# Seven items routed into expert slots, the eighth run densely through all experts

## The diff under test

Items are routed in four groups, (0,1), (2,3), (4,5) and (6). Item 7 gets the router's weights alone and goes densely through all experts, each token's product multiplied by its weight (zero for experts not chosen). Expert and dense steps become chains of the weave. Weights of experts 0 to 3 are loaded into the first attention's weight buffers after its last use; those of 4 to 7 as before, in two DMAs. Rows have a buffer for each expert and are scaled in place, by halves. The closing sums are pipelined, the normalising goes to ScalarE. In the weave, heads past the attention's end are put at 0.52 a gap instead of 1.0, and up to two at a time. `LAST_UNITS` of 999 lies past the last unit, 131.

```diff
+LAST_UNITS = 999
+M_LAG = 2
+DENSE_LAG = 2
+DENSE_START = 16
-LATE = {"PE": {"out": -0.5, "av": 0.5, "xT": 0.5, "ot": 0.5}, ...
+LATE = {"PE": {"out": -0.5, "av": 0.5, "xT": 0.5, "ot": 0.5, "x1": -0.5, "eo": -1}, ... "ACT": {..., "er": 0.5}
+GROUPS = ((0, 1), (2, 3), (4, 5), (6,), (7,))
+ROUTED = 4
+EARLY = NE // 2
-    tuple(("send", k, t) for k in range(TOP) for t in range(PT))
+    tuple(("send", k, t) for t in range(PT) for k in range(TOP))
+def expert_steps():
+    steps = [("er", 0)]
+    for e in range(NE):
+        steps += [("er", e + 1)] * (e + 1 < NE) + [("eh", e, f) for f in range(FC)]
+        steps += [("eo", e - 1, c) for c in range(CC // 2)] * (e > 0)
+    return steps + [("eo", NE - 1, c) for c in range(CC // 2)]
+def dense_steps(p):
+    steps = []
+    for e in range(NE):
+        steps += [("dh", p, e, h) for h in range(2)] + [("do", p, e - 1)] * (e > 0)
+    return steps + [("do", p, NE - 1), ("end", p, "sum"), ("end", p, "norm")]
+ENDS = ((0, "sum"), (1, "sum"), (0, "norm"), (2, "sum"), (1, "norm"), (3, "sum"), (2, "norm"), (3, "norm"))
...
-        if b % 2:
-            chain([("m", b // 2, what) for what in M_STEPS],
-                  lambda b=b: all(since(("xT", ("x1", b - n)), STEP_LAG) for n in (0, 1)))
+    for p, items in enumerate(GROUPS):
+        chain([("m", p, what) for what in (wanted if p < ROUTED else WEIGHED)],
+              lambda p=p, items=items: all(since(("xT", ("x1", b)), STEP_LAG) for b in items) and
+              (p == 0 or ("m", p - 1, "into" if p < ROUTED else "weights") in done))
+    chain([("early",)], lambda: since(("out", 0, BATCH - 1), EARLY_LAG))
+    chain([("experts",)], lambda: ("out",) + ATT[-1] in done)
+    chain(expert_steps() + [("back",)] + [("end", q, what) for q, what in ENDS], lambda: ("experts",) in done and
+          since(("m", ROUTED - 1, ("send", TOP - 1, NT * len(GROUPS[ROUTED - 1]) - 1)), EXPERT_LAG))
+    for p in range(ROUTED, len(GROUPS)):
+        chain(dense_steps(p), lambda p=p: since(("m", p, "weights"), DENSE_START) and ("experts",) in done and
+              (p == ROUTED or ("do", p - 1, NE - 1) in done))
...
-        rate = 1.0 if late else FIRST_PER_GAP if unit < FIRST_UNITS else HEADS_PER_GAP
-        credit = [min(c + rate, 1.5) for c in credit]
-        if p2 and credit[1] >= 1 and since(("nm", p2[0][0]), MAX_LAG):
+        rate = LAST_PER_GAP if unit >= LAST_UNITS else FIRST_PER_GAP if unit < FIRST_UNITS else HEADS_PER_GAP
+        credit = [min(c + rate, 2.5) for c in credit]
+        while p2 and credit[1] >= 1 and since(("nm", p2[0][0]), MAX_LAG):
...
-        rows = part_of(hostS, P, 0, [NROWS, CC, ROW])
-        ysc = part_of(hostP, P, 0, [2, CC * D])
+        rows = part_of(hostX, P, at, [NE, CC, ROW])
...
+                elif what == "early":
+                    sync.wait_ge(*G.filled(("y", ("a0", BATCH - 1))))
+                    for e in range(EARLY):
+                        sync.dma_start(w1e[e], dram["m_w1"][e]).then_inc(*s_we[0].inc("w"))
+                        sync.dma_start(w2e[e], dram["m_w2"][e].rearrange("(c p) h -> p c h", p=P)).then_inc(*s_we[0].inc("w"))
...
+            def weigh_rows(e, half):
+                key = ("ye", e, half)
+                cs = slice(CC // 2 * half, CC // 2 * half + CC // 2)
+                dve.wait_ge(*G.filled(key))
+                v.tensor_tensor(out=rows[:, e, cs, 0:D],
+                                in0=G.bank(key)[:, 0:CC // 2 * D].rearrange("p (c d) -> p c d", c=CC // 2),
+                                in1=rows[:, e, cs, D:D + 1].to_broadcast([P, CC // 2, D]),
+                                op=ALU.mult).then_inc(*G.empties(key))
...
+            def dense_hidden(p, e, h):
...
+                for f in range(2):
+                    at = (2 * h + f) * P
+                    ins = t_.matmul(out_[:, f * SEQ:(f + 1) * SEQ], w1e[e][:, at:at + P], xT[:, b], start=True, stop=True)
+            def dense_out(p, e):
...
+                for t in range(NT):
+                    for f in range(FC):
+                        ins = t_.matmul(out_[:, t * D:(t + 1) * D], hidd[(NE * i + e) % 2][:, f, halves[t]], w2e[e][:, f],
+                                        start=(f == 0), stop=(f == FC - 1))
```

More of the change, by code:

```diff
@@ L40 @@
 NOWHERE = 1 << 20
-NROWS = 4
 PT = 2 * NT
@@ L162 @@
 FIRST_UNITS = 20
+LAST_UNITS = 999
+LAST_PER_GAP = 2.0
+LAST_LAG = 1
+M_LAG = 2
+DENSE_LAG = 2
+DENSE_START = 16
 STORE_LAG = 2
@@ L245, in weave @@
               lambda b=b: since(("ot", NG * JOBS.index(("last", b)) + NG - 1), STEP_LAG))
-        if b % 2:
-            chain([("m", b // 2, what) for what in M_STEPS],
-                  lambda b=b: all(since(("xT", ("x1", b - n)), STEP_LAG) for n in (0, 1)))
+    for p, items in enumerate(GROUPS):
+        wanted = [what for what in M_STEPS if len(what) != 3 or what[0] != "send" or what[2] < NT * len(items)]
+        chain([("m", p, what) for what in (wanted if p < ROUTED else WEIGHED)],
[8 more added lines that the diff above has]
+              (p == ROUTED or ("do", p - 1, NE - 1) in done))
     for n, (k, b) in enumerate(JOBS):
@@ L294, in weave @@
             items, ready, last = one
-            lag = 1 if items[0][0] == "fill" else {"high": 1, "mid": 1}.get(items[0][-1], STEP_LAG)
+            lag = 1 if items[0][0] in ("fill", "er", "eh", "eo") else DENSE_LAG if items[0][0] in ("dh", "do") else \
+                LAST_LAG if unit >= LAST_UNITS else M_LAG if items[0][0] == "m" and items[0][1] < ROUTED - 1 else \
+                1 if items[0][0] == "m" else {"high": 1, "mid": 1}.get(items[0][-1], STEP_LAG)
             if now < last + lag or (last < 0 and not ready()):
@@ L431, in build @@
         earlier = sb("earlier", [P, P], BF16)
-        half = sb("half", [P, 2])
+        half = sb("half", [P, PT])
         sbias = sb("sbias", [D, 1])
@@ L531, in build @@
         slot_i = sb("slot_i", [P, PT, TOP], U32)
-        w1e = part_of(hostX, P, 0, [NE, FF])
-        w2e = part_of(hostX, P, NE * FF, [NE, FC, D])
-        c_sb = [part_of(hostX, P, k * TOKENS, [BATCH * NT, D]) for k in range(TOP)]
-        rows = part_of(hostS, P, 0, [NROWS, CC, ROW])
-        xTe = part_of(hostS, P, NROWS * CC * ROW, [2, CAPACITY])
-        hid = part_of(hostS, P, NROWS * CC * ROW + 2 * CAPACITY, [2, FC, CAPACITY])
-        ysc = part_of(hostP, P, 0, [2, CC * D])
+        LATER = NE - EARLY
+        dead = [t[:].rearrange("p c d -> p (c d)") if len(t.shape) == 3 else t[:] for t in (a0_wq, a0_wk, a0_wv, a0_wo)]
+        w1l = part_of(hostX, P, 0, [LATER, FF])
+        w2l = part_of(hostX, P, LATER * FF, [LATER, FC, D])
+        w1e = [t[:, 0:FF] for t in dead] + [w1l[:, e] for e in range(LATER)]
+        w2e = [t[:, FF:2 * FF].rearrange("p (c h) -> p c h", c=FC) for t in dead] + [w2l[:, e] for e in range(LATER)]
+        at = 2 * LATER * FF
+        rows = part_of(hostX, P, at, [NE, CC, ROW])
+        xTe = part_of(hostX, P, at + NE * CC * ROW, [2, CAPACITY])
+        a1_wof = a1_wo[:].rearrange("p c d -> p (c d)")
+        hid = [[t[:, h * CAPACITY:(h + 1) * CAPACITY] for t in pair for h in range(2)]
+               for pair in ((a1_wq[:], a1_wk[:]), (a1_wv[:], a1_wof))]
+        ydense = [t[:, 0:NT * D].rearrange("p (t d) -> p t d", t=NT) for t in (f_wih, f_whh)]
+        ends = lg[:].rearrange("p t a n -> p (t a n)")
+        estats = part_of(ends, P, 0, [BATCH * NT, 6])
+        emv = part_of(ends, P, 96, [BATCH * NT, 2])
+        eve, erstd, eshift = [part_of(ends, P, 128 + 16 * k, [BATCH * NT]) for k in range(3)]
+        ROUTED_TILES = NT * sum(len(items) for items in GROUPS[:ROUTED])
+        c_sb = [part_of(hostS, P, k * ROUTED_TILES * D, [ROUTED_TILES, D]) for k in range(TOP)]
+        hidd = [part_of(hostS, P, TOP * ROUTED_TILES * D, [FC, SEQ]), rope[:]]
         banks = ctx.enter_context(nc.psum_tensor("banks", [P, 8, 512], F32))
@@ L567, in build @@
         s_out = signal("y_stored", 16)
[L568 to L571, removed]
+        s_rows = [signal(f"expert_rows_loaded{b}", 16) for b in range(NE)]
+        s_back = signal("expert_outputs_sent", 16)
+        s_we = [signal(f"expert_weights_loaded{e}", 16) for e in range(2)]
+        s_part = [signal(f"expert_sums_loaded{g}", 16) for g in range(ROUTED)]
         slots_d = nc.dram_tensor("slots_d", (SLOTROWS, ROW), F32, kind="Internal").ap()
@@ L589, in rope_of, with tiles_of, count, at_of @@
             return NC * b + c
+        def tiles_of(p):
+            return slice(NT * GROUPS[p][0], NT * GROUPS[p][-1] + NT)
+        def count(p):
+            return NT * len(GROUPS[p])
+        def at_of(p):
+            return 0 if p < ROUTED else NT * (p - ROUTED + 1)
         def tiles(b):
@@ L685, in _ @@
[L685 to L702, removed]
+                elif what == "early":
[3 more added lines that the diff above has]
+                        sync.dma_start(w2e[e], dram["m_w2"][e].rearrange("(c p) h -> p c h", p=P)).then_inc(*s_we[0].inc("w"))
+                elif what == "experts":
```

(210 more changed lines are left out.)

138 lines of the change are left out of this document (43 added, 95 removed).

## The program it belongs to

```python
xf = x.reshape(-1, hs)                                    # 2048 tokens x 128
capacity = int(CAPACITY_FACTOR * TOP_K * T / E)           # 2 * 2048 / 8 = 512
scores = softmax(xf @ w_router)
expert_weights, top_experts = top_k(scores, 2)
# an expert takes its tokens in order; those past its 512 slots are dropped
xb = zeros(E * capacity + 1, hs).at[slot].set(xf[src])[:-1].reshape(E, capacity, hs)
h = gelu(einsum('ech,ehf->ecf', xb, w1))                  # f = 512
y = einsum('ecf,efh->ech', h, w2)
out = zeros(T, hs).at[src].add(flat_w * valid * y)
x = layernorm(x + out + bias)
```

## Baseline

| | before |
|---|---|
| median of three runs | 1337.56 us (1335.82 to 1346.32) |
| profiled execution: time / span | 1341.51 / 1339.7 us |
| PE, weight loads, DVE | 1145.6, 839.9, 858.1 us busy (86, 63, 64%) |
| ACT, POOL | 734.5, 567.5 us busy (55, 42%) |
| mean granted TensorE clock | 0.929 |
| DMA packets, MB | 75757, 84.05 |

### Its profile

How to read it: one execution, slowest core, us unless ns; L and a number is a source line. 1 busy time by engine, 2 the same in 40 slices (tenths; PEclk the granted TensorE clock), 3 DMA queues, 4 the chain that set the end, 5 groups by cost and what they waited for, 6 DMA issues and landing times.

```text
span 1339.7 us, 28492 instructions
## 1 busy us (share of the span) xinstructions
PE 1145.6 (86%) x9850; PEld 839.9 (63%) x9850; DVE 858.1 (64%) x2481; ACT 734.5 (55%) x2210; POOL 567.5 (42%) x636
## 2 busy tenths in 40 slices
PE   6789999899998989999998899998999987762870
PEld 4567677576776666766776666766666665431650
DVE  4457567577677867775775777787778786442004
ACT  3545656466575665666656556665665664432320
POOL 4332332354334632463225456555546554123352
PEclk9999999699999999998999999999999999665995
DMA  9321201221112211221002222222212222301113
GB/s 254 96 79 28 80 20 32 58 78 53 33 59 55 69 41 33 77 61 60 20 2 86 53 56 72 70 55 66 77 47 74 51 81 88 103 11 47 37 49 97
DMA packets 75757, 84.05 MB, mean 63 GB/s; under 512 B 13589, under 2 KB 56772, under 8 KB 75616
## 3 DMA queue, kind: packets, MB, share of 16 engines
q1 hardware_dynamic: 71216, 73.90, 19.4%
q0 software_dynamic: 3104, 7.97, 2.0%
q10 hardware_dynamic: 1296, 0.36, 0.1%
HBM read 46.37 MB, written 18.94 MB: 49 GB/s over the span
## 4 chain that ended last, share of the span: by engine, by line
PE 57%; DVE 14%; ACT 10%; issue 9%; POOL 5%; DMA 3%; SPq 1%; POOLq 0%; ACTq 0%; DVEq 0%
PE banks L1442 7%; PE banks L1492 7%; ACT hostX L901 7%; PE banks L1593 5%; PE banks L1472 4%; PE banks L1426 4%; PE banks L1506 4%; PE banks L1469 4%; PE banks L1579 3%; PE banks L1552 2%; PE banks L1623 2%; PE banks L1481 2%; DVE nm L1158 2%; PE banks L1785 2%; PE banks L1452 2%
## 5 line engine op out<-in xcount | busy, mean ns | idle before, releaser
L780 POOL TENSOR_TENSOR hostX<-hostX,rsum 128x256 f32<-128x256 f32 (+1 forms) x256 | 206.7, 829 | 317.0 <-DVE rsum L1075 315.1
L989 ACT ACTIVATE hostP<-banks 128x512 f32<-128x512 f32 (+1 forms) x384 | 217.0, 572 | 105.1 <-PE banks L1579 70.6
L901 ACT ACTIVATE hostX<-banks,nmax 128x128 f32<-128x128 f32 (+1 forms) x512 | 208.2, 429 | 0.0
L1158 DVE TENSOR_REDUCE nm<-banks 128x2 f32<-128x512 f32 x256 | 173.5, 682 | 47.3 <-PE banks L1552 46.0
L1481 PE MATMUL banks<-ident,hostX 128*128 128x128 f32 x768 | 118.9, 275 | 5.5 <-DVE nm L1158 4.5
L1593 PE MATMUL banks<-hostP,va 128*32 128x256 f32 (+1 forms) x1536 | 105.3, 395 | 15.6 <-ACT hostP L989 14.5
L1492 PE MATMUL banks<-hostX 128*64 128x256 f32 (+1 forms) x1024 | 116.1, 349 | 2.3 <-DVE hostX L1082 1.8
L1579 PE MATMUL banks<-hostS 75*128 75x256 bf16 x512 | 104.0, 293 | 8.7 <-DMA hostS<-nmp 5.0
L901 ACT ACTIVATION_READ_ACCUMULATOR hostX<-banks,nmax 128x1 f32 x512 | 110.7, 216 | 0.0
L1426 PE MATMUL banks<-mask,identb 128*128 128x128 bf16 x768 | 86.1, 225 | 27.0 <-ACT hostX L901 25.9
L1492 PEld LDWEIGHTS banks<-hostX 128*64 128x64 f32 x1024 | 64.5, 140 | 66.9 <-issue 49.2
(11 more groups left out here) (290 smaller groups left out, 2529.8 us busy)
## 6 DMA issues: line engine op xcount, KB each, us to landing
hostX<-hostX SPq DMA_DIRECT2D x256, 64.0 KB, 2.0
hostS<-parts_d SPq DMA_DIRECT2D x48, 288.0 KB
hostS<-parts_d SPq DMA_DIRECT2D x144, 96.0 KB
parts_d<-part SPq DMA_DIRECT2D x48, 192.0 KB, 2.3
hostX<-in_m_w SPq DMA_DIRECT2D x16, 256.0 KB, 6.1
slots_d<-hostP POOLq DMA_DIRECT2D x1, 2080.0 KB, 15.6
hostS<-slots_d SPq DMA_DIRECT2D x8, 260.0 KB, 2.8
sums_d<-hostP POOLq DMA_DIRECT2D x1, 2048.0 KB, 14.6
```

The source lines that it names most:

```text
L780: ins = g.tensor_tensor(out=here, in0=here, op=ALU.mult, in1=rsum[:, p % 2, t].unsqueeze(2).to_broadcast([P, 2, hi - lo]))
L901: ins = a.activation(probs[:, p % NPR, r, lo:hi], xs[:, r, lo:hi], ACT.Exp, bias=nmax[:, p % 2, t, r:r + 1], accum_out=sums[:, p % 2, t, r ...
L989: a.activation(px[:, m % NPX, 0:width], G.bank(key)[:, 0:width], ACT.Exp)\
L1158: ins = v.tensor_reduce(nm[:, n % 2, :, h], s.rearrange("p (t n) -> p t n", t=2), AX.X, ALU.max, negate=True)
```

## Measured

New time over old: 0.987, so faster.

| | before | after |
|---|---|---|
| median | 1337.05 us (1335.82 to 1346.32, 4 runs) | 1320.14 us (1312.04 to 1324.96, 4 runs) |
| ratio, 95% interval | | 0.987 [0.984, 0.991] |
| profiled execution: time / span | 1341.51 / 1339.7 us | 1312.04 / 1310.3 us |
| PE / DVE / ACT / POOL busy | 1145.6 / 858.1 / 734.5 / 567.5 us | 1164.5 / 869.2 / 747.8 / 561.8 us |
| mean granted TensorE clock | 0.929 | 0.952 |

What follows compares the result with a forecast made beforehand. The prediction took a chain of latencies, with no engine full, to set the end of the last 160 us. Its terms, -20 - 6 - 14 - 5 + 27 = -18, gave 1319 us, between 1300 and 1338.

Steps and rivals of the forecast that it cites:

- Earlier rows: Last 160 us: item 6 no longer waits for item 7; first rows near 1208 instead of 1229.5, about 20 us earlier.
- the risk that stretches the last attention by 10 us: Slower case: the weave at 0.52 heads a gap to the end stretches the last attention by 10 us; chance slower 0.13.
- Row buffers: Expert stage: eight row buffers instead of four remove TensorE's later waits for rows, about 6 us.
- Closing: Last product to end, 43 us: few sends after it, four pipelined groups, ScalarE normalising; 14 us less.
- Dense work: Item 7 through all eight experts on TensorE, on the path: 31 us added, about 27 at the full clock.
- Half of the weights away from the crowded stretch: Stretch after 1120: half of the weights leave it, estimated to give 5 us.

## Looking back

### Why the prediction's time was met, and which of its steps were wrong

The forecast was 1319 us, and 1320.14 was measured (1312.44 in a second session). That the time was met is in part luck, as errors of both signs offset each other. The main cause of the gain is the reworked expert stage and closing, and not the earlier rows of item 6, which the forecast put first. With item 7 put back into a routed pair and the weave's rate of attention heads put back to 1.0 a gap, so that only row buffers, scaling in place, early weights, shorter routing lags and the pipelined closing are left of the change, the kernel took 1319.7 us beside 1334.8 before and 1312.4 with the whole change. From the last matmul of the second attention's last output projection to the end it needs 191.9 us, against 211.0 before and 185.5 with all of it. So 19 of 25.5 us come from the expert stage (from the first rows on TensorE to the end of the last routed product, 70.6 to 62.0 us) and the closing (from there to the end, 39.4 to 29.3 us), and 6 from routing item 6 alone, running item 7 densely and weaving slower, together. These three bring the first rows 26 us forward (from 100.6 to 75.0 us after that matmul) and give 19 us back behind them (62.0 + 29.3 us become 74.2 + 36.3). The 6 us stand in the traces; the intervals of the two times overlap. The stretches are those of single executions; the medians of the whole kernel moved by 17 and 22 us.

- Earlier rows (forecast: some 20 us for no longer waiting for item 7, first rows near 1208). The first rows were there at 1199.9, and counted from the last output projection 75.2 us instead of 101.0: 26 us. The direction was right. What makes it possible was misjudged: the slower weave was named only as the risk that stretches the last attention by 10 us. It does stretch it (item 7's sum behind the cross attention comes 83.6 us after the projection, and 71.3 with the rate alone put back at 1.0), but the experts run beside it. With the rate alone put back the first rows were only 8 us earlier than before (93.2), the dense work still had to be paid, and the kernel took 1335.3 us, ratio to before 0.998. Item 6's sum is there at nearly the same time with either rate (47.3 and 48.5 us). The routing of items 4 and 5, whose steps have a lag counted in gaps, is what moves: with fewer heads in a gap its sends start 12 us earlier (52.8 instead of 65.1 us), and item 6 is routed behind it.
- Row buffers (forecast: 6 us). In the kernel without split and slow weave the expert stage is 8.6 us shorter: TensorE's 5.7 idle us are gone, and the granted clock is 0.96 instead of 0.93. Right, and a little too small.
- Closing (forecast: 14 of 43 us). The 43 were a misreading: the row taken for the end of the last product is that of the last but one expert. The last two experts' products stand in one row of TensorE's timeline of the kernel before, which ends at 1300.3, so 39.4 us are left:

```profile
1292.95 7.31 PE L1772 MATMUL banks<-hostX,hostS 128*128 128x128 f32 x64
```

Without split and slow weave the closing took 29.3 us, 10 less and 4 short of the forecast. In the changed kernel it took 36.3 us, and only 3 of the 10 are left. Item 7's last experts end it: the gelu of one of them stands in ScalarE's fixed order behind the first normalising, which waits for sums, and TensorE waits 7.6 us.

- Dense work (forecast: 27 us, all on the path). The size was right: one expert's dense products take 3.5 us of TensorE in the full expert stage (0.87 + 0.87 + 1.78), 28 for all eight. That all of it lies on the path was wrong. Leaving out seven of the eight experts shortened the stretch by 15 us, about 2 for each expert. Part of the work fills the time in which the routed sums travel: TensorE is busy with it for 21 us of the closing. So 15 x 8/7 = 17 us is an estimate for all eight, 10 less than forecast. With the rate alone put back, where item 7's attention no longer runs beside the experts, the expert stage was 24.3 us longer than without split and slow weave (86.3 and 62.0).
- Half of the weights away from the crowded stretch (forecast: 5 us). Loading them late again gave 1315.4 us, not slower. The part up to the first scores of item 7's attention took 23.7 us with 4 MB and 24.2 with 2; the first rows came 3 us later, in a profile in which TensorE had the lower granted clock (0.50 instead of 0.93) from 33 to 45 us after the projection. No run shows the term; what lowered the clock there stays open.

In the stretches the terms are 25.8 us for the rows, 8.6 for the buffers and 10.1 for the closing, against 12.1 and 7.0 us that item 7's work adds to the expert stage and the closing: 25.4 us less, where the forecast's sum has 18. The gains of rows and buffers were put 8 us too low and the cost of item 7 was put 8 us too high; against that, the gains of the closing and the weights were put 4 and 5 us too high.

The trip of the sums stays on the path in all these kernels: the last scatter of 128 rows of 512 bytes lands 2.1 us after its start, before and after the change. The Trainium skill, on its page "DMA: Bandwidth & Descriptors", section "Anatomy of one DMA — SWDGE (gpsimd) path", gives a fixed part of about 2.0 us and a part that grows with the bytes; for 64 KB that is an estimate of 2.15 us, and the trace agrees.

Not tried apart: row buffers, scaling by halves and pipelined closing, each alone. The traces tell only their stages: in the closing, about 2 us come from fewer sends behind the last product (8.0 us from the last product to the end of the sends before, 6.0 in the kernel without split and slow weave), and about 8 from the part behind the sends, in which the four groups now overlap. What the split and the slower weave would give without the new buffers and closing was not measured either.

### What to carry to other kernels

A step that is moved ahead of a dependency pays only if the steps in front of it come early too; here, with item 7 split off, one constant of the schedule decided between all of the gain (ratio 0.987 and 0.983) and none of it (0.998). Work added to fill idle time should end before the chain that it hides behind, or it becomes the end, and in an engine's fixed order it should not stand behind an instruction that waits for memory: here that cost a wait of 7.6 us. When a change bundles several ideas, put its parts back alone and in pairs: the headline with the slower weave was worth 6 of 25 us here.

### What the runs showed of the hardware

A scatter of 128 rows by GpSimd occupies it for 0.97 us, and the next starts 0.30 us later, so the 32 sends of the experts are 41 us of GpSimd; those behind the last routed product stand open, 8.0 us before and 6.0 in the kernel without split and slow weave. One program's time moved by 10 us and more between executions (1309.8 to 1325.0 us for the changed kernel). The start of the last output projection moved by 12 us (1118.4 to 1130.3) among six profiles of kernels that share the weave up to it, but for the place of the weight loads in one. The stretch behind it was 185.5 and 185.6 us in two profiles of the changed kernel, of executions of 1310.5 and 1312.0 us. For a change of 1%, stretches counted from a common instruction told more than the whole time of a single execution.
